# Copying and adding the shared experts' output ahead of the last four experts' weights

**Profile.** The page is one execution under the profiler, slowest core; times in us unless marked ns, Lnnn a source line. Parts: engine busy times, 40 slices in busy tenths (PEclk is TensorE's granted clock), DMA queues, the critical chain, the costliest instruction groups (busy, mean ns, idle before and its releaser), DMA issues. The chain is left out here.

```text
span 662.7 us, 10740 instructions
## 1 busy us (share of the span) xinstructions
PE 576.7 (87%) x3483; PEld 489.0 (74%) x3484; DVE 464.7 (70%) x864; ACT 377.0 (57%) x868; POOL 357.1 (54%) x296
## 2 busy tenths in 40 slices
PE   6699999999999999999999999999987567389840
PEld 5578888888888888888878888888775445378830
DVE  2876778786866878687878677786754777755546
ACT  2466756574656666565746565565654254546644
POOL 3486666566656656665667565565510106625552
PEclk9999999999999999999999999999999878779975
DMA  6331322131313213121312132221130326745534
GB/s 207 94 80 49 80 49 64 49 80 48 78 34 97 48 48 80 48 65 49 81 47 51 47 98 54 58 49 47 41 65 0 98 72 194 220 94 154 158 124 131
DMA packets 62883, 53.55 MB, mean 81 GB/s; under 512 B 13953, under 2 KB 52881, under 8 KB 62833
## 3 DMA queue, kind: packets, MB, share of 16 engines
q1 hardware_dynamic: 60576, 46.74, 27.6%
q0 software_dynamic: 2256, 6.17, 2.6%
HBM read 24.81 MB, written 11.30 MB: 54 GB/s over the span
## 5 line engine op out<-in xcount | busy, mean ns | idle before, releaser
L534 DVE TENSOR_TENSOR PT_diag<-turn,PT_diag 128x128 fp32r<-128x128 f32 (+3 forms) x128 | 61.7, 482 | 70.4 <-ACT PT_diag L433 70.3
L433 ACT ACTIVATE PT_diag<-turn 128x128 fp32r<-128x128 f32 (+3 forms) x128 | 55.9, 437 | 94.2 <-PE turn L650 94.2
L333 POOL TENSOR_TENSOR QT<-rotated,QT 128x512 fp32r<-128x512 f32 x32 | 41.6, 1298 | 121.0 <-ACT QT L408 121.0
L521 DVE TENSOR_REDUCE neg_max<-S 128x1 f32<-128x128 f32 (+7 forms) x128 | 95.2, 744 | 5.1 <-PE S L633 5.0
L442 ACT ACTIVATE probs<-S,neg_max 128x128 f32<-128x128 f32 (+7 forms) x128 | 95.3, 744 | 2.8 <-DVE neg_max L521 2.2
L479 DVE TENSOR_TENSOR rotated<-flat,x_place 128x512 f32<-128x512 f32 x64 | 67.6, 1057 | 39.5 <-ACT flat L402 39.5
L348 POOL TENSOR_TENSOR swapped<-swapped,x_place 128x512 f32<-128x512 f32 x60 | 91.8, 1530 | 3.8 <-DMA swapped<-flat 3.8
L650 PE MATMUL turn<-ident_a,probs 128*128 128x128 f32 x576 | 87.3, 274 | 5.6 <-DVE PT_full L534 2.9
L352 POOL TENSOR_TENSOR rotated<-rotated,swapped 128x512 f32<-128x512 f32 x60 | 77.9, 1298 | 9.0 <-POOL swapped L348 0.5
L629 PE MATMUL S<-KT,QT 128*128 128x512 f32 (+1 forms) x192 | 75.4, 393 | 6.1 <-ACT probs L442 5.6
L650 PEld LDWEIGHTS turn<-ident_a,probs 128*128 128x128 f32 x576 | 68.1, 140 | 14.2 <-ACT probs L442 4.0
(11 more groups left out here) (272 smaller groups left out, 1659.0 us busy)
## 6 DMA issues: line engine op xcount, KB each, us to landing
swapped<-flat SPq DMA_DIRECT2D x128, 128.0 KB, 2.3
x_rows<-rows_in SPq DMA_DIRECT2D x31, 128.0 KB, 2.1
rows_in<-zero_row SPq DMA_DIRECT2D x15, 256.0 KB, 3.2
raw_qk<-L_attn_w_aq SPq DMA_DIRECT2D x16, 128.0 KB, 2.4
raw_qk<-L_attn_w_ak SPq DMA_DIRECT2D x16, 128.0 KB, 2.4
raw_v<-L_attn_w_av SPq DMA_DIRECT2D x16, 128.0 KB, 2.5
raw_o<-L_attn_w_ao SPq DMA_DIRECT2D x8, 256.0 KB, 3.2
raw<-L_ffn_Wu SPq DMA_DIRECT2D x16, 128.0 KB, 2.6
```

Of the source, the lines that this page charges most:

```text
L333: nc.gpsimd.tensor_tensor(lo, raw, hi.bitcast(F32), ALU.subtract).then_inc(ready, 1)
L433: nc.scalar.activation(out, turn_ps[k % 2][:, 0:n * P].rearrange("p (a b) -> p a b", a=n), ACT.Copy).then_inc(turn_hi, 1)
L521: nc.vector.tensor_reduce(neg_max[:, i:i + 1], S_ps[i % 2][:, 0:(i + 1) * P], AX.X, ALU.max, negate=True).then_inc(max_ready, 1)
L534: nc.vector.tensor_tensor(turned_place(1, (i - 2) % NT, part)[0], turn_ps[k % 2][:, 0:n * P].rearrange("p (a b) -> p a b", a=n), hi.bitcas ...
```

**Old kernel.**

| | before |
|---|---|
| time, median of 3 runs (lowest to highest) | 667.62 us (664.94 to 669.51) |
| the profiled execution's own time | 664.44 us |
| its span in the trace | 662.7 us |
| busy: PE, DVE, ACT, POOL | 87%, 70%, 57%, 54% |
| granted TensorE clock, 570 to 577 us | 0.74 |
| granted TensorE clock, 577 to 584 us | 0.50 |
| granted TensorE clock, 592 to 620 us | 1.00 |
| load of one tile's rows (x_rows), issue to landing, median | 2.1 us |
| a scatter of rows on POOL (L947), issued at 570.49 us | 3.86 us |

**Computes.**

```python
def _L0_ffn_ref(x, router_w, router_bias, Wu, Wg, Wd, Su, Sg, Sd):   # 16 experts, top 2, 1 shared
    flat = x.reshape(Bx * Tx, D)
    logits = flat @ router_w.T
    scores = jax.nn.softmax(logits, axis=-1)
    _, topk_idx = jax.lax.top_k(logits + router_bias, TOPK)
    topk_scores = jnp.take_along_axis(scores, topk_idx, axis=-1)
    topk_scores = topk_scores / topk_scores.sum(-1, keepdims=True)
    combine = jnp.einsum('nk,nke->ne', topk_scores, jax.nn.one_hot(topk_idx, N_EXPERTS, dtype=scores.dtype))
    out = jnp.zeros_like(flat)
    for e in range(N_EXPERTS):
        h = jax.nn.silu(flat @ Wu[e]) * (flat @ Wg[e])
        out = out + combine[:, e:e + 1] * (h @ Wd[e])
    for s in range(N_SHARED):
        out = out + jax.nn.silu(flat @ Su[s]) * (flat @ Sg[s]) @ Sd[s]
    return out.reshape(Bx, Tx, D)
x = L0_attn_x
x = _layernorm(x + _L0_attn_ref(x, L0_attn_w_aq, L0_attn_w_ak, L0_attn_w_av, L0_attn_w_ao), axis=-1)
x = _layernorm(x + _L0_ffn_ref(x, L0_ffn_router_w, ..., L0_ffn_Sd), axis=-1)
```

**Change tried.** On ScalarE the four copies of Y to yT, and on VectorE the four additions to x1, move ahead of the blocks of weights 14 to 17. TensorE's and SyncE's programs stay as they are.

```diff
             high(i)
         hidden_of(2)
         hidden_of(3)
-        for i in range(12, NE):
+        for i in range(12, 14):
             high(i)
         act.wait_ge(down_full, NS * NW)
         for w in range(NW):
             for m in range(MC):
                 nc.scalar.activation(yT[:, m, w * W:(w + 1) * W], Y_ps[m][w][:], ACT.Copy).then_inc(y_copied, 1)
+        for i in range(14, NE):
+            high(i)
 ...
         nc.vector.tensor_copy(packed[:], packed_f[:]).then_inc(owner_ready, 1)
-        for i in range(12, NE):
+        for i in range(12, 14):
             low(i)
         for b in range(NT // 2):
             dve.wait_ge(y_turned, b + 1)
             both = slice(2 * b, 2 * b + 2)
             nc.vector.tensor_tensor(y[:, both], banks[b][:].rearrange("p (t m) -> p t m", m=M),
                                     x1[:, both, 0:M], ALU.add).then_inc(sum_ready, 1)
+        for i in range(14, NE):
+            low(i)
```

**Forecast.** The walk was taken to wait for the last of weight splits, sum and first rows; with the sum early, rows at 579.3 us replace 582.57. 667.6 - 3.3 gives 664.3 us, between 661.3 and 667.3.

**Effect.** The edit saved 0.61% of the run time.

The kernel with the change took 663.38 us (median of 15 runs, 662.0 to 665.52), the kernel before 667.0 us (15 runs, 664.94 to 669.51). The ratio is 0.9939, with a 95% interval of 0.9925 to 0.9954: 0.6% faster, 4.1 us by the ratio and 3.6 us by the medians. It is a small gain, but its interval is clear of 1. The profiled execution took 662.46 us, its span is 660.7 us.

A forecast was written before the change was run, and what follows sets the result against it.

The forecast's parts named there:

- the sum ends last: Before TensorE's tile walk: of splits, sum and first rows, the sum ends last, at 582.52 us; the last split ends at 578.08.
- the copies ahead of the last transfers without delaying them: ScalarE's copies run from 570.85 to 572.9 us; the last weight still reaches ScalarE near 576.3 us.
- two splits behind the additions: On VectorE, two splits of about 0.9 us behind the additions end the last split a few tenths later, 578.1 to 579.0.
- the forecast's order of steps: Copies on ScalarE, then turns on TensorE (at most 3.7 us), then VectorE's additions, ending by about 577.3 us at low clock.
- the reload of the raw buffers: The weights' transfers hang on the splits of experts before the moved block, so the last weight arrives near 576.3 us.
- the bound by the rows: First rows from DRAM: loads go out at 577.20 us, land 2.1 us later at 579.3; the walk starts then, saving 3.2 us.
- a microsecond more: Possible extra saving at the walk's start if the last scatters, one of 3.86 us beside VectorE's unbroken splits, get through earlier.
- a few tenths to be lost behind the start: Allowance for more of the walk's first tiles running at the low clock, as TensorE idles between turns and walk.
- The slower course that the forecast named: Low clock shifts into the walk's dense part: 10 us at half clock gives about 674 us; chance of over 1% slower 0.03.

**Why the prediction was right, and which term was sized too small.**

The main cause of the 4.1 us is shown: the shared experts' copy, turn and addition stood behind the last split of the weights, and the routed experts' walk on TensorE waited for them. They now run while the last two blocks of weights are in transfer. Counted from the last VectorE instruction ahead of the moved stretch (the end of the cast that makes the list of owners, "the mark" below), the walk started after 12.41 us before and after 8.59 and 8.20 us in two traces of the change. With the whole sum left out the last split ended at 8.12 us, against 8.49 and 8.10 us with the change, so no more than 0.4 us of the sum is left on the path in these traces; the additions delayed the last split by about 0.1 us in the first trace of the change and not at all in the second.

- That the sum ends last and the last weight's split 4.4 us ahead of it: right, by the kernel before (582.52 against 578.08 us).
- That the change moves the copies ahead of the last transfers without delaying them: right but for some tenths. ScalarE took up the last block 6.5 and 6.3 us behind the mark (6.1 before), and the last split ended at 8.5 and 8.1 (7.9 before), inside the range of 7.9 to 8.8 that the forecast gave as 578.1 to 579.0 us. The forecast spoke of two splits behind the additions; the change leaves four there.
- That both halves are needed, which the forecast's order of steps implies: shown. With ScalarE's copies alone ahead of weight 14 the walk started 1.6 and 1.9 us earlier, by the copy and turn, while the four additions, 2.5 us, stayed behind the last split; the whole time fell by 0.05% in one series (ratio 0.9995, 0.9972 to 1.0019) and 0.2% in another (0.998, 0.9963 to 0.9997). VectorE's additions alone made the kernel slower (ratio 1.0064, 1.0039 to 1.0088), as four splits then waited behind an addition that had no operand yet.
- That the reload of the raw buffers hangs on the two splits left ahead: right. With both halves ahead of weight 12 the last split ended at 11.4 us behind the mark, and the gain was gone (ratio 0.9994, 0.9968 to 1.002).
- The term that missed is the bound by the rows. The forecast took the issue of their loads, 577.20 us, as fixed, and so started the walk at 579.3 and saved 3.2 us; "a microsecond more" stood beside it as a possibility, outside the sum. In the change the loads went out 5.3 us behind the mark instead of 7.0, the rows ceased to be a bound, and the splits at 8.5 set the start. The walk started 3.8 us earlier in that trace and 4.2 in the other.
- Part of the good fit is luck. The forecast named a few tenths to be lost behind the start and left them out of its sum too. From the walk's start to the end of the span it took 80.63 and 80.80 us in the two traces of the change against 80.13 before, so 0.5 and 0.7 us were lost there, and from the mark to the end 3.3 and 3.5 us were gained: two terms outside the sum partly cancelled. By the ratio the gain is 4.1 us (3.1 to 5.0), by the medians 3.6, where 3.3 was forecast. The time forecast, 664.3 us, is 0.9 us above the measured 663.38; 0.6 us of that comes from the kernel before, whose median over 15 runs is 667.0 and not 667.6.
- The low clock cost little of this. TensorE does idle between turns and walk (4.68 us), and the walk begins at half clock (0.50 from 580 to 583 us), but it did so before as well (0.50 from 582.5 to 585 us): from its first to its sixth tile the walk took 9.03 us before and 9.06 us after, and from the walk's first matmul to its last 54.8 us before and 54.9 and 55.1 us in the two traces of the change. The other 0.4 us were lost behind TensorE's last matmul, and their cause stays open. The slower course that the forecast named, low clock in the dense part of the walk, did not come: from 592 to 620 us the granted clock was 1.00 in both.

Why the rows came earlier is shown only in part. GpSimd's scatter that met VectorE's splits took 3.86 us where four splits ran without a gap (before, and without the sum) and 2.11 to 2.12 us where two did (the change, and ScalarE's copies alone); with VectorE's additions alone moved it took 2.56 us, as it began about 0.44 us earlier against the two splits. In all of these it ended 0.83 to 0.84 us after the last split of the run. So with the gap the scatter is about 1.75 us shorter. In the two traces with the long run one more scatter was still to come behind it, and in the others none. That is not the work of the moved instructions: when VectorE began the list of owners (566.68 us before, 568.00 after), GpSimd had begun 11 scatters in those two traces and 12 in the change and with ScalarE's copies alone, and ScalarE left the old order only behind that point (from 569.46 us on in the change). The shorter scatter alone would take the loads from 7.0 to about 5.3 us behind the mark (an estimate, 7.04 less 1.75), early enough to free the walk from the rows; no run has the change with the extra scatter.

**What to carry to other kernels.**

When two streams of work meet at one barrier, put first on each engine the one whose operands are already there, and behind it the one that is still in transfer; do it on every engine of the chain, since ScalarE's half alone gave under a third of the gain in the whole time (1.3 and 0.3 us by the ratio, of 4.1) and VectorE's half alone was a loss. Move no further than what the transfers' own reloads allow. To compare traces whose upstream differs by a microsecond, count from the last instruction that is the same in both programs: here that made a 4 us effect readable to a few tenths, where single spans differed by 2.

**What the runs showed of the hardware.**

A GpSimd indirect scatter that starts while VectorE's splits run (tensor_tensor with both inputs in SBUF, the on-chip memory) is held by them. A scatter alone takes 0.96 us. In the kernel before, GpSimd in the timeline, 569 to 576 us, beside VectorE's run of four splits from 569.97 to 573.51 us:

```profile
569.22 0.96 POOL L947 DMA_INDIRECT rows_in<-xa,place  x1 [0.30 <-issue]
570.49 3.86 POOL L947 DMA_INDIRECT rows_in<-xa,place  x1 [0.30 <-issue]
574.65 0.96 POOL L947 DMA_INDIRECT rows_in<-xa,place  x1 [0.30 <-issue]
```

In the kernel after, GpSimd's last two scatters, beside a run of two splits from 571.29 to 573.10 us:

```profile
570.55 0.96 POOL L947 DMA_INDIRECT rows_in<-xa,place  x1 [0.30 <-issue]
571.82 2.11 POOL L947 DMA_INDIRECT rows_in<-xa,place  x1 [0.31 <-issue]
```

The end follows the run in both: 574.35 and 573.93 us, 0.84 and 0.83 us after it. A single split does the same: in the kernel after, a scatter from 562.37 us beside a split from 561.77 to 562.73 us took 1.20 us and ended 0.84 us after it. But a run does not always hold the scatter to its end: with three splits in a row, from 553.37 to 556.11 us in the kernel before, a scatter from 554.65 us took 1.43 us and ended 0.03 us ahead of the run's end; in all eight traces such a run of three has a scatter of 1.43 us beside it. These runs don't show when GpSimd gets in between two splits. A scatter that starts ahead of the splits is not held: in the kernel before, one from 563.49 us took 0.96 us though two splits ran from 563.74 us, and these took their usual 1.81 us. By the Trainium skill, "SBUF — State Buffer", section "Who interferes with whom", a VectorE instruction with two SBUF inputs contends with a GpSimd instruction that reads SBUF, and the one that comes second blocks until the other is done. The traces agree where the scatter comes second, and show that GpSimd can be held over several such instructions rather than one (four of 0.9 us, 3.54 us together). Where the scatter came first, at 563.49 us, they show no splits held: 1.81 us for two. No experiment here replaced the splits' operands, so the contention as the cause is the page's, and the lengths are the traces'.

The turns follow the granted clock: the same eight transposes took 1.97 us at a granted clock of 0.50 (1.2 GHz), when TensorE had idled for 7.3 us before them, and 1.09 us at 1.00 (2.4 GHz), when they followed the down projections after 1.18 us. In the change the walk did not wait for the turns, so this was worth little there, but it is part of why the sum ended so early.
